# Sums of squares of two pairs folded into one row of 128 partitions before TensorE's reduction

**Profile.** How to read it: one execution, slowest core, us unless ns; L and a number is a source line. 1 busy time by engine, 2 the same in 40 slices (tenths; PEclk the granted TensorE clock), 3 DMA queues, 4 the chain that set the end, 5 groups by cost and what they waited for, 6 DMA issues and landing times.

```text
span 2729.9 us, 60409 instructions
## 1 busy us (share of the span) xinstructions
PE 2680.4 (98%) x16002; PEld 2208.8 (81%) x16002; DVE 2125.8 (78%) x5415; ACT 2115.8 (78%) x4906; POOL 1873.6 (69%) x1236
## 2 busy tenths in 40 slices
PE   7999999999999999999999999999999999999996
PEld 5888888888888888888888888888888888888885
DVE  6877777778777787777877877787777877777775
ACT  6777877777777787777877777777777777777775
POOL 4776767767666676766767667676766766667675
PEclk9999999999999999999999999999999999999998
DMA  8667666666766766676676666666667666676764
GB/s 286 189 182 193 188 191 192 187 197 192 191 193 182 203 188 190 177 195 196 190 192 184 186 185 183 192 190 192 191 177 208 193 190 191 177 209 186 194 175 129
DMA packets 246172, 520.47 MB, mean 191 GB/s; under 512 B 40872, under 2 KB 175888, under 8 KB 245753
## 3 DMA queue, kind: packets, MB, share of 16 engines
q1 hardware_dynamic: 244889, 512.83, 67.4%
q10 hardware_dynamic: 864, 2.97, 0.3%
HBM read 512.18 MB, written 3.52 MB: 189 GB/s over the span
## 4 chain that ended last, share of the span: by engine, by line
PE 97%; issue 1%; DMA 1%; DVE 0%; POOL 0%; ACT 0%; SPq 0%; POOLq 0%; DVEq 0%; ACTq 0%
PE banks L810 93%; PE banks L781 4%; DMA raw_all<-L_conv_train_feats 0%; DMA te_rkb<-rkd 0%; DMA rkd<-rk_rows 0%; PE banks L825 0%; SPq L233 0%; POOL tsc_all L510 0%; DVE lo_all L646 0%; POOL prods L527 0%; POOL terms L541 0%; DVE banks L719 0%; DVE banks L635 0%; DVE banks L721 0%; PE banks L791 0%
## 5 line engine op out<-in xcount | busy, mean ns | idle before, releaser
L670 DVE CUSTOM_DVE_ANT_0 banks<-banks,labb 121x484 f32<-121x484 f32 x1920 | 1270.8, 668 | 553.2 <-ACT banks L400 546.3
L400 ACT ACTIVATE banks<-banks 121x484 f32<-121x484 f32 x1920 | 1078.5, 562 | 571.0 <-PE banks L810 555.0
L810 PE MATMUL banks<-hi_all,te_hi 128*121 128x484 f32 x3840 | 1164.4, 384 | 6.1 <-ACT hi_all L447 5.3
L810 PE MATMUL banks<-lo_all,te_hi 128*121 128x484 f32 x3840 | 1156.2, 382 | 4.2 <-issue 4.2
L810 PE MATMUL banks<-hi_all,te_lo 128*121 128x484 f32 x3840 | 1156.4, 382 | 0.0
L504 POOL TENSOR_TENSOR sumsq<-sq_all 128x484 f32<-128x484 f32 x484 | 597.3, 1234 | 805.5 <-DVE lo_all L646 805.1
L510 POOL TENSOR_TENSOR tsc_all<-raw_all,rkb 128x968 f32<-128x968 f32 x483 | 1102.9, 2283 | 27.4 <-DMA rkb<-rkd 27.4
L810 PEld LDWEIGHTS banks<-hi_all,te_hi 128*121 128x121 f32 x3840 | 694.4, 183 | 158.1 <-issue 19.1
L810 PEld LDWEIGHTS banks<-lo_all,te_hi 128*121 128x121 f32 x3840 | 701.2, 183 | 148.5 <-issue 5.6
L810 PEld LDWEIGHTS banks<-hi_all,te_lo 128*121 128x121 f32 x3840 | 701.1, 183 | 142.4
L646 DVE TENSOR_TENSOR lo_all<-tsc_all,hi_all 128x968 fp32r<-128x968 f32 x481 | 623.3, 1296 | 0.0
(11 more groups left out here) (68 smaller groups left out, 457.2 us busy)
## 6 DMA issues: line engine op xcount, KB each, us to landing
raw_all<-L_conv_train_feats SPq DMA_DIRECT2D x494, 484.0 KB, 7.3
rkb<-rkd SPq DMA_DIRECT2D x485, 242.0 KB, 6.8
labb<-labd SPq DMA_DIRECT2D x482, 228.8 KB
te_both<-L_conv_test_feat SPq DMA_DIRECT2D x17, 484.0 KB, 8.9
te_both<-L_conv_train_labels SPq DMA_DIRECT2D x32, 226.9 KB, 3.7
rkd<-rk_rows SPq DMA_DIRECT2D x260, 2.8 KB
te_rkb<-rkd SPq DMA_DIRECT2D x17, 242.0 KB, 5.7
one<-quotd SPq DMA_DIRECT2D x68, 58.6 KB
```

Of the source, the lines that this page charges most:

```text
L400: act.activation(bank, bank, ACT.Exp, accum_out=column(den, par, s, t)).then_inc(exped, 1)
L670: dve.tensor_tensor_reduce(out=s_bank[(s * JT + t) % BANKS], in0=s_bank[(s * JT + t) % BANKS], in1=labb[s % LAB][:, :], scale=1.0, scalar=0.0,
L810: mm = pe.matmul(s_bank[(s * JT + t) % BANKS], te_part(te, par, c, t), part[:, c, :], start=(k == 0), stop=(k == 5))
```

**Starting point.**

- time, median of 3 runs: 2731.92 us (2730.7 to 2733.91)
- profiled execution: its own time, its span: 2732.06 us, 2729.9 us
- TensorE (PE) busy: 2680.4 us, 98%
- VectorE (DVE) busy: 2125.8 us, 78%
- ScalarE (ACT) busy: 2115.8 us, 78%
- GpSimd (POOL) busy: 1873.6 us, 69%
- chain that ended last: PE 97%: L810 (scores) 93%, L781 (`norm`) 4%
- granted TensorE clock, mean: 0.996 of full speed

**Reference program.**

```python
tr = jnp.transpose(train_feats, (1, 2, 0, 3, 4)).reshape(nseq, c, nmem * p2)
te = jnp.transpose(test_feat, (1, 2, 0, 3, 4)).reshape(nseq, c, p2)
tr = tr / jnp.sqrt(jnp.einsum('bij,bij->bj', tr, tr))[:, None, :]
te = te / jnp.sqrt(jnp.einsum('bij,bij->bj', te, te))[:, None, :]
sim = jnp.einsum('bij,bik->bjk', te, tr)
sim = sim.reshape(nseq, p2, nmem, p2).transpose(2, 0, 1, 3)
p = jax.nn.softmax(softmax_temp * sim, axis=3)
pmt_down = jnp.einsum('mnij,mnj->mni', p, labels_down)
# then: upsampling to 88 x 88, mean and deviation over the 30 frames, a blend with x
```

**Change tried.** The two sums of squares of a pair of pairs are written to two tiles, `own` (even pair) and `mate` (odd pair). ScalarE copies the upper 64 partitions of `own` to the lower half of a PSUM bank, and the lower 64 partitions of `mate` to its upper half (`air`). VectorE adds each half to the 64 partitions that stayed, and so writes one row of 128 partitions that holds both pairs (`fold`). `norm` then takes three such rows in place of six, with weights that have one column for each half of the partitions. `air` and `fold` run in the first three pairs of each body (u = 0, 1, 2); `norm` stays behind the scores of the pair u == 2 and waits for the third fold. The bank used is the one of `norm` and the roots. The cut diff:

```diff
@@ scalar
+            def air(b, x, n2):
+                act.wait_ge(added, n2 * TWO + (2 * x + 2))
+                if x % FOLDS == 0:
+                    act.wait_ge(root, b * RSQ)
+                else:
+                    act.wait_ge(folded, n2 * TWO + 2 * (x - FOLD0))
+                act.copy(fold_bank[0:P // 2], own[P // 2:P, x % OWN, :]).then_inc(aired, 1)
+                act.copy(fold_bank[P // 2:P], mate[0:P // 2, x % MATE, :]).then_inc(aired, 1)
...
                         exps(q, s, par, 1, guarded)
+                        if u < FOLDS:
+                            air(n2 * (TWO // U) + (s // U + 2), (s // U + 2) * FOLDS + u, n2)
                         exps(q, s, par, 2, guarded)
                         round_up(q + ROUND, s + ROUND)
                         exps(q, s, par, 3, guarded)
@@ gpsimd
-            def add(q, s, bodies=0):
-
-                pool.wait_ge(squared, q + 1)
-                if s >= SUM:
-                    pool.wait_ge(normed, bodies + ((s - SUM) // U + 1))
-                pool.tensor_tensor(sumsq[:, s % SUM, :], sq[s % 2][:, 0, :], sq[s % 2][:, 1, :], ALU.add).then_inc(added, 1)
+            def add(q, s, n2=0):
+                pool.wait_ge(squared, q + 1)
+                x = s // 2
+                if s % 2 == 0:
+                    if x >= FOLD0 + OWN:
+                        pool.wait_ge(normed, n2 * (TWO // U) + ((x - OWN) // FOLDS + 1))
+                    to = own[:, x % OWN, :]
+                else:
+                    if x >= FOLD0 + MATE:
+                        pool.wait_ge(normed, n2 * (TWO // U) + ((x - MATE) // FOLDS + 1))
+                    to = mate[:, x % MATE, :]
+                pool.tensor_tensor(to, sq[s % 2][:, 0, :], sq[s % 2][:, 1, :], ALU.add).then_inc(added, 1)
@@ vector
+            def fold(x, n2):
+                dve.wait_ge(aired, n2 * TWO + 2 * (x - FOLD0 + 1))
+                dve.tensor_tensor(own[0:P // 2, x % OWN, :], fold_bank[0:P // 2], own[0:P // 2, x % OWN, :], ALU.add).then_inc(folded, 1)
+                dve.tensor_tensor(own[P // 2:P, x % OWN, :], fold_bank[P // 2:P], mate[P // 2:P, x % MATE, :], ALU.add).then_inc(folded, 1)
...
                             if t == 0:
                                 take_rest(q + REST, s + REST)
+                            if t == 2 and u < FOLDS:
+                                fold((s // U + 2) * FOLDS + u, n2)
@@ tensor
-            def norm(b, s, test):
-
-                pe.wait_ge(added, b * U + U)
+            def norm(b, x0, n2, test):
+
+                pe.wait_ge(folded, n2 * TWO + 2 * (x0 + FOLDS - FOLD0))
                 if test is not None:
                     pe.wait_ge(te_added, test + 1)
-                pe.wait_ge(root, b * RSQ)
-                rows = U if test is None else U + 1
+                rows = FOLDS if test is None else FOLDS + 1
                 for r in range(rows):
                     for g in range(4):
                         at = slice(g * JP, (g + 1) * JP)
                         mm = pe.matmul(n_bank[32 * g:32 * g + 32, 0:JP],
-                                       (first6 if test is None else first7)[:, :] if r == 0 else hots[:, 31 - r:63 - r],
-                                       te_ss[:, at] if r == U else sumsq[:, (s + r) % SUM, at],
+                                       hots[:, 31 - U:63 - U] if r == FOLDS else hots2[:, 30 - 2 * r:62 - 2 * r],
+                                       te_ss[:, at] if r == FOLDS else own[:, (x0 + r) % OWN, at],
                                        start=(r == 0), stop=(r == rows - 1))
                 mm.then_inc(normed, 1)
```

More of the change, by code:

```diff
@@ L28 @@
 RAW = 20
-SUM = 10
+OWN = 5
+MATE = 5
 RK = 4
@@ L59 @@
 MIX = 9
+FOLDS = U // 2
+FOLD0 = FIRST // 2
 def upsampling():
@@ L107, in build @@
         sq = [sq_all[:, s] for s in range(2)]
-        sumsq = sb("sumsq", [P, SUM, PIX])
+        own = sb("own", [P, OWN, PIX])
+        mate = sb("mate", [P, MATE, PIX])
         rkb = [sb(f"rkb{s}", [P, PIX]) for s in range(RK)]
@@ L123, in build @@
         te_lo = sb("te_lo", [P, 2 * CC * PIX], F32R)
-        first6 = sb("first6", [P, 32])
-        first7 = sb("first7", [P, 32])
         hots = sb("hots", [P, 64])
+        hots2 = sb("hots2", [P, 64])
         root_r = sb("root_r", [P, JP])
@@ L180, in build @@
         n_next = psum[0][:, 1, 0:JP]
+        fold_bank = n_bank[:, 0:PIX]
         n_sum, n_y, n_z = (n_bank[:, k * P:k * P + JP] for k in range(3))
@@ L197, in build @@
             sem(k) for k in ("paired", "summed_up", "lined", "evened", "mixed", "inverted", "certified", "blended"))
+        aired, folded = sem("aired"), sem("folded")
         laid, first_scaled, carried = sem("laid"), sem("first_scaled"), sem("carried")
@@ L483, in _ @@
         def _(pool):
-            pool.memset(first7[:, :], 1.0).then_inc(inited, 1)
-            pool.memset(first6[:, :], 1.0).then_inc(inited, 1)
             pool.memset(hots[:, :], 0.0).then_inc(inited, 1)
+            pool.memset(hots2[:, :], 0.0).then_inc(inited, 1)
             pool.memset(one[:, :, :], 0.0).then_inc(inited, 1)
@@ L490, in _ @@
             pool.memset(ones[:, :], 1.0).then_inc(inited, 1)
-            pool.wait_ge(inited, 3)
-            pool.memset(first7[:, 1:7], 0.0).then_inc(inited, 1)
-            pool.memset(first6[:, 1:6], 0.0).then_inc(inited, 1)
+            pool.wait_ge(inited, 2)
             pool.memset(hots[:, 31:32], 1.0).then_inc(inited, 1)
@@ L497, in _ @@
             pool.memset(num[:, 1, :], 1.0).then_inc(inited, 1)
-            def add(q, s, bodies=0):
-                pool.wait_ge(squared, q + 1)
-                if s >= SUM:
-                    pool.wait_ge(normed, bodies + ((s - SUM) // U + 1))
-                pool.tensor_tensor(sumsq[:, s % SUM, :], sq[s % 2][:, 0, :], sq[s % 2][:, 1, :], ALU.add).then_inc(added, 1)
+            pool.wait_ge(inited, 10)
+            pool.memset(hots2[0:P // 2, 30:31], 1.0).then_inc(inited, 1)
+            pool.wait_ge(inited, 11)
+            pool.memset(hots2[P // 2:P, 31:32], 1.0).then_inc(inited, 1)
+            def add(q, s, n2=0):
+                pool.wait_ge(squared, q + 1)
+                x = s // 2
[8 more added lines that the diff above has]
+                pool.tensor_tensor(to, sq[s % 2][:, 0, :], sq[s % 2][:, 1, :], ALU.add).then_inc(added, 1)
             def scale(q, s, loads):
@@ L564, in finish @@
                 pool.tensor_tensor(blend[:, :], certain[:, :], xin[:, :], ALU.add).then_inc(blended, 1)
-            pool.wait_ge(inited, 13)
+            pool.wait_ge(inited, 12)
             pool.sem_inc(paired, 1)
@@ L585, in _ @@
                     pool.wait_ge(rest, q + (REST + 1))
-                    add(q + SQUARE, s + SQUARE, n2 * (TWO // U))
+                    add(q + SQUARE, s + SQUARE, n2)
                     scale(q + SCALE, s + SCALE, n2 * (TWO // RK) + ((s + SCALE) // RK + 1))
@@ L732, in _ @@
                 inverse_root(1, step)
-            dve.wait_ge(inited, 13)
+            dve.wait_ge(inited, 12)
             def sequences(guarded):
@@ L781, in norm, with row @@
                         mm = pe.matmul(n_bank[32 * g:32 * g + 32, 0:JP],
-                                       (first6 if test is None else first7)[:, :] if r == 0 else hots[:, 31 - r:63 - r],
-                                       te_ss[:, at] if r == U else sumsq[:, (s + r) % SUM, at],
+                                       hots[:, 31 - U:63 - U] if r == FOLDS else hots2[:, 30 - 2 * r:62 - 2 * r],
+                                       te_ss[:, at] if r == FOLDS else own[:, (x0 + r) % OWN, at],
                                        start=(r == 0), stop=(r == rows - 1))
                 mm.then_inc(normed, 1)
-            def row(of, to, r, first):
+            def row(of, to, r):
                 for c in range(CC):
                     for g in range(4):
-                        mm = pe.matmul(to[32 * g:32 * g + 32, :], first[:, :] if r == 0 and c == 0 else hots[:, 31 - r:63 - r],
+                        mm = pe.matmul(to[32 * g:32 * g + 32, :], hots[:, 31 - r:63 - r],
                                        of[:, c, g * JP:(g + 1) * JP], start=(r == 0 and c == 0), stop=(r == U - 1 and c == CC - 1))
@@ L828, in _ @@
             pe.sem_inc(lined, 1)
-            pe.wait_ge(inited, 10)
+            pe.wait_ge(inited, 7)
             pe.sem_inc(normed, 2)
@@ L833, in _ @@
                 pe.wait_ge(squared, q + 1)
-                row(sq[q % 2], n_next if q >= U else n_sum, q % U, first6 if q >= U else first7).then_inc(added, 1)
+                row(sq[q % 2], n_next if q >= U else n_sum, q % U).then_inc(added, 1)
                 if q == 0:
                     pe.wait_ge(te_squared, 1)
-                    row(te_sc, n_sum, U, None).then_inc(te_added, 1)
+                    row(te_sc, n_sum, U).then_inc(te_added, 1)
             pe.wait_ge(carried, 1)
+            pe.wait_ge(inited, 12)
             pe.wait_ge(first_scaled, 1)
@@ L848, in _ @@
                     if u == 2:
```

(2 more changed lines are left out.)

**Forecast.** TensorE was taken to bound the kernel: a stall of 1.95 us less 0.69 us saved is 1.26 us a body, times 80 is 101 us, on 2732 gives 2832 us, range 2780 to 2880.

**Outcome.** New time over old: 1.1233, so slower.

The changed kernel takes 3069.84 us (median of 4 runs, 3067.8 to 3072.64) against 2732.91 us before: a ratio of 1.1233, 95% interval 1.1216 to 1.125. That is 337 us more, 4.2 us for each of the 80 bodies. The forecast of 2832 us had the sign and about 30% of the size, and its range ended at 2880 us.

A forecast was written before the change was run, and what follows sets the result against it.

The forecast's parts named there:

- It gives back 0.69 us a body, 55 us.: In TensorE's `norm`: three rows fewer at 0.23 us a row save 0.69 us a body, 55 us in all.
- The reduction gets a new wait, and nothing wins it back.: Ahead of `norm`: TensorE must wait for the third fold, and has no slack elsewhere to recover the lost time.
- The forecast's own way to the other side: Third fold ends within the last tile's 1.3 us: stall nearly nil, time near 2680 us; chance of faster 0.10.
- The adds take 0.65 us each.: VectorE's two adds after the third weighing: about 0.65 us each, by the 0.664 us multiply of 484 columns from PSUM.
- The stall is 1.95 us.: TensorE ahead of `norm`, once a body: about 1.8 us until the fold is done, taken as 1.95 us with lag.
- the forecast's own sum: ScalarE ahead of the third fold: copies about 0.5 us each, 0.48 us idle there, so the exponential ends near 18.2.
- The forecast allowed 0.2 us for all of that: VectorE's load close to TensorE's 5.3 us: a lag of a few tenths may add up over the three pairs.

**Why the prediction was wrong: the right wait, but too short, and no term for the clock.**

**The main cause.** After the change TensorE's in-order stream has a wait in it, once a body, for a row of work that begins late: two copies on ScalarE, the exponential of the third tile, its weighing on VectorE, two adds. TensorE is through with its scores long before. It stood still for 267.5 us in all (80 waits of 3.34 us on the mean), was granted 1.2 GHz, half its clock, for some microseconds behind 66 of the 78 between the first body and the last, and lost about 103 us by that. The shorter reduction gave back 49 us. 267.5 + 102.9 - 49.1 = 321 us, of a measured 337. The filled kernel that gave the 103 us still had about 47 us at half its clock, the kernel before 22 us, which is up to 13 us of the rest. With the reduction moved one pair later, the inverse roots behind it moved along and nothing left out, the kernel took 2691.46 us, 41 us less than before the change. That settles it: the added work itself is nearly free (8 us over a kernel without it), the wait for it isn't.

**"It gives back 0.69 us a body, 55 us."** Right within 6 us: the shorter reduction alone took 2683.25 us, 49 us or 0.61 us a body less than before. The forecast divided the whole reduction by its six rows, 0.23 us each, but 0.11 us of it stays whatever the rows, and a row is worth 0.21 us.

**"The reduction gets a new wait, and nothing wins it back."** Right. The wait heads TensorE's list after the change, and every run in which it was shortened, filled or removed came out faster than the changed kernel, by 103 to 387 us. The forecast's own way to the other side, a third fold that ends within the last tile's 1.3 us, did not come about: even with the copies left out, TensorE waited 2.54 us.

**"The adds take 0.65 us each."** Right, 0.65 and 0.67 us, as long as one operand is in PSUM.

**"The stall is 1.95 us."** This is the first step that failed; it was 3.34 us, 1.39 us a body or 111 us too little. The row of copies, exponential, weighing and adds was priced from one body of the kernel before, the thirtieth, in which both helpers stand idle waiting for TensorE. That is what the change took away. It was also a quick body: its third weighing ends 0.36 us after TensorE is ready for the reduction, where the mean of all 80 bodies is 0.69 us. In the same body after the change the stall was 2.79 us. Measured from the moment at which TensorE is ready, the third exponential starts at -0.26 us where the forecast put about -0.86 us, the weighing starts at +0.84 us and not at about -0.25 us, and the adds take 1.35 us after 0.62 us of weighing, as forecast. Both misses lie ahead of the adds.

Of the exponential's 0.6 us, 0.17 us is a slip in the forecast's own sum: with 0.48 us of idle time used up, two copies of 0.5 us move an exponential that began at 1017.29 to an end at 1018.37 and not at 1018.2. Another 0.17 us is the size of the copies, 0.58 us from start to start and not 0.5. The rest is a lag that is carried from the two pairs ahead: the first exponential of the third pair starts 0.92 us after TensorE has gone on to the next tile on the mean of all bodies, and it was 0.21 us before the change. ScalarE takes 5.39 us on the mean from the second pair to the third, TensorE 5.28 us, so a lag once gained (0.9 us in bodies where ScalarE also squares or rounds the test frame) isn't made up ahead of the reduction. The weighing's further 0.5 us is VectorE, which does the rounding's rest and an older tile's weighing first. The forecast allowed 0.2 us for all of that. With the copies left out the wait was still 2.54 us, and with the adds left out and the reduction released by the copies 0.35 us, so most of the stall comes from the part of the row behind the copies.

**The clock was left out of the sum.** This is the second step that failed. In mid-run the kernel before never shows less than 1.00 of the clock, and TensorE never stands still there. After the change the granted clock goes to 0.50 behind most of the stalls, for example from 1145 to 1148 us after TensorE had stood idle for 2.79 us. With twelve throwaway matmuls put into the stall, its end unmoved, the clock was back at 0.992 and the time fell by 102.9 us. So a microsecond of stall was worth 1.39 us here ((267.5 + 102.9) / 267.5). The Trainium skill's page "TensorE: Matmul & The Clock Gate", section "HAM oscillation — how this bites in real kernels", describes a kernel whose matmul bursts are parted by waits and start cold again each time. By that, the trace agrees for 66 of 78 waits (0.50 of the clock in the microseconds after them, 0.952 on the mean of the run), and doesn't for the other 12.

**Put together.** 80 x (3.34 + 1.29 - 0.61) = 322 us for the three terms as measured, against 80 x (1.95 - 0.69) = 101 us as forecast. Of the 238 us by which the forecast fell short, 111 us is the length of the wait, 103 us the clock and 6 us the smaller gain; some 17 us are left, of which the clock may hold up to 13.

**What to carry to other kernels.**

Work that is moved off the bottleneck engine must be finished before that engine's stream asks for it: look up where in the stream the result is taken, and take it a stage later if it comes late (2691 us in place of 3070 us here, for the same work). Price such a chain with the helpers loaded as they'll be after the change, not with their idle time of before, and carry the lag over the stages ahead. And price a stall of TensorE that lasts some microseconds above its length: what it loses in clock afterwards comes on top (1.29 us behind 3.34 us here, nothing behind stalls of up to 1.2 us), and throwaway matmuls can tell the two apart.

**What the runs showed of the hardware that had not been expected.**

- An add of 64 x 484 float32 on VectorE took 0.65 to 0.67 us with one operand in PSUM, and hardly varied (0.665 to 0.668 us for the second add). With both operands in SBUF it took between 0.66 and 2.77 us (2.17 us on the mean for the second add). A GpSimd instruction ran beside every one of the 272 adds of over 1 us, its multiply beside 240 of them. GpSimd's multiply went from 2.28 to 2.42 us on the mean. The Trainium skill's page "SBUF — State Buffer", section "Who interferes with whom", says that a VectorE instruction with two SBUF inputs contends with a GpSimd instruction that reads SBUF, and one with at most one SBUF input, outside VectorE's two-port modes, doesn't. By that, the runs agree, with these numbers. The copy to PSUM, which looks like a detour, thus also kept the adds clear of GpSimd.
- Whether a stall is followed by the lower clock varies between stalls of the same length. In the changed kernel 66 of the 78 stalls between the first body and the last were; one of 2.79 us that ended at 1144.47 was, one of 2.79 us that ended at 2648.42 wasn't. With ScalarE's copies left out 38 of 78 were, with VectorE's adds left out (stalls of up to 1.2 us between the first body and the last) none.
